# A fused adaLN attention and routed feed-forward kernel: first products by halves of the tokens, unread products in TensorE's waits, rows by free banks

**Profile.** The page is one execution under the profiler, slowest core; times in us unless marked ns, Lnnn a source line. Parts: engine busy times, 40 slices in busy tenths (PEclk is TensorE's granted clock), DMA queues, the critical chain, the costliest instruction groups (busy, mean ns, idle before and its releaser), DMA issues.

```text
span 232.7 us, 3286 instructions; the slowest of 8 cores (228.0 to 232.7 us)
## 1 busy us (share of the span) xinstructions
PE 213.1 (92%) x1172; PEld 112.6 (48%) x1172; DVE 169.6 (73%) x357; ACT 101.1 (43%) x135; POOL 162.1 (70%) x91
## 2 busy tenths in 40 slices
PE   7379999899999999999999899999999989999482
PEld 3177455545555454555445345544544544537151
DVE  0776687584998767766777869587867895387985
ACT  0458455644545563446335433652553356420030
POOL 4129444299869979786879779989979999970220
PEclk9979799999999999999999999999999999999978
DMA  5910000000000000000000000000000000000002
GB/s 99 241 25 0 0 4 0 0 3 2 0 0 4 0 1 3 1 0 0 3 1 0 0 3 1 1 0 4 0 0 3 2 0 0 3 0 1 0 0 90
DMA packets 5295, 2.88 MB, mean 12 GB/s; under 512 B 2920, under 2 KB 4768, under 8 KB 5280
## 3 DMA queue, kind: packets, MB, share of 16 engines
q1 hardware_dynamic: 3616, 2.55, 4.3%
q10 hardware_dynamic: 1664, 0.14, 0.6%
HBM read 2.13 MB, written 0.52 MB: 11 GB/s over the span
## 4 chain that ended last, share of the span: by engine, by line
PE 70%; DVE 16%; POOL 6%; DMA 3%; issue 2%; ACT 1%; SPq 0%; DVEq 0%; POOLq 0%; ACTq 0%
PE psum L1106 22%; PE psum L1087 14%; PE psum L1059 8%; POOL prob_sum L436 6%; DVE mx L751 5%; PE psum L1096 5%; DMA x_sb<-in_x 3%; PE psum L1120 3%; PE psum L1014 2%; PE psum L1114 2%; PE psum L1166 2%; PE psum L1031 1%; PE psum L1015 1%; PE psum L1008 1%; PE psum L1021 1%
## 5 line engine op out<-in xcount | busy, mean ns | idle before, releaser
L436 POOL TENSOR_TENSOR prob_sum<-prob_sum,probs 128x1024 f32<-128x1024 f32 x46 | 109.5, 2381 | 23.9 <-ACT probs L529 20.0
L751 DVE TENSOR_REDUCE mx<-psum 128x2 f32<-128x1024 f32 x64 | 78.0, 1222 | 31.1 <-PE psum L1059 30.4
L529 ACT ACTIVATE probs<-psum 128x1024 f32<-128x1024 f32 x64 | 62.5, 1023 | 68.7 <-PE psum L1096 68.2
L1106 PE MATMUL psum<-probs,v 128*64 128x512 f32 x256 | 62.2, 605 | 0.0
L1059 PE MATMUL psum<-k_hi,q_hi 64*128 64x512 f32 x128 | 29.5, 458 | 0.9 <-DVE mx L751 0.9
L1106 PEld LDWEIGHTS psum<-probs,v 128*64 128x64 f32 x256 | 15.4, 136 | 30.8 <-issue 24.7
L1087 PE MATMUL psum<-q_hi,k_hi 64*128 64x512 f32 x128 | 25.9, 400 | 0.4 <-DVE mx L751 0.4
L768 DVE RECIPROCAL rden<-den_sb 128x128 f32<-128x128 f32 x28 | 25.8, 934 | 0.3 <-ACT den_sb L508 0.3
L1087 PE MATMUL psum<-q_lo,k_hi 64*128 64x512 f32 x128 | 25.3, 390 | 0.0
L1087 PE MATMUL psum<-q_hi,k_lo 64*128 64x512 f32 x128 | 25.2, 389 | 0.0
L1096 PE MATMUL psum<-m_rows,minus 64*128 64x512 f32 x128 | 25.2, 388 | 0.0
(11 more groups left out here) (202 smaller groups left out, 246.3 us busy)
## 6 DMA issues: line engine op xcount, KB each, us to landing
x_sb<-in_x SPq DMA_DIRECT2D x2, 256.0 KB, 6.1
wmod_sb<-in_wmod SPq DMA_DIRECT2D x1, 384.0 KB, 7.6
w_stage<-in_w_v SPq DMA_DIRECT2D x1, 256.0 KB, 8.1
wo_sb<-in_w_out SPq DMA_DIRECT2D x1, 256.0 KB, 7.8
out<-x2b SPq DMA_DIRECT2D x2, 128.0 KB, 1.9
out<-w_stage SPq DMA_DIRECT2D x2, 128.0 KB, 1.8
m_rows<-mT SPq DMA_DIRECT2D x14, 2.0 KB
w_stage<-in_w_qk SPq DMA_DIRECT2D x1, 192.0 KB, 5.6
```

The lines of the kernel that those rows point to most:

```text
L436: G.tensor_tensor(total, so_far, probs[(n * JT + t) % RING][:], ALU.add).then_inc(summed, 1)
L529: A.activation(probs[j % RING][:], scores(j).rearrange("p k n -> p (k n)"), ACT.Exp, scale=SCALE).then_inc(exp_done, 1)
L751: V.tensor_reduce(mx2[:, i % 2, :, i // 2], rows_banks(r), AX, ALU.max).then_inc(rows_max, 1)
L1106: mm = T.matmul(ps_o[head * DH:(head + 1) * DH, :], v[:, t, h * DH:(h + 1) * DH], probs[j % RING][:, head * BANK:(head + 1) * BANK], start ...
```

**Timings so far.**

| | us |
|---|---|
| median of 3 runs | 233.56 (233.47 to 236.89) |
| the profiled execution, its own time | 234.53 |
| its span on the slowest core (core 4) | 232.7 |
| spans of the eight cores | 228.0 to 232.7 |
| TensorE matmuls busy | 213.1 (92%) |
| VectorE busy | 169.6 (73%) |
| GpSimd busy | 162.1 (70%) |
| ScalarE busy | 101.1 (43%) |
| share of the chain that ended last: TensorE, VectorE, GpSimd, DMA | 70%, 16%, 6%, 3% |

**Computes.**

```python
mod = (_silu(L0_c) @ L0_wmod).reshape(L0_c.shape[0], 6, 1, -1)
sa, ca, ga, sb, cb, gb = (mod[:, i] for i in range(6))
ga, gb = ...                               # sign kept, magnitude at least 0.25
h = _layernorm(x) * (1 + ca) + sa
q, k = split(h @ W_qk + b_qk)              # 8 heads of 64
v = h @ W_v + b_v
attn = softmax(q @ k.T * 64 ** -0.5)
x = x + ga * (_layernorm((attn @ v) @ W_out + b_out, gamma, beta) + h) * 2 ** -0.5
h = _layernorm(x) * (1 + cb) + sb
w = softmax(h @ gate_w.T); top 2 of 8 experts
x = x + gb * (h @ W_lin.T + b_lin + sum over the two: w * (h @ left[e]) @ right[e])
```

**Patch.** In the prologue, LayerNorm of x is split into two halves of the tokens, each with constants of its own; VectorE normalizes the first two tiles, ScalarE the other six. A tile is transposed once instead of twice, and both `h_hi` and `h_raw` are read from the same bank, in quarters of 256 tokens, ScalarE first. The first half's products, and the row steps 0 to 3 that need no other tokens, stand ahead of the second half's statistics, turning and products in the engines' queues. TensorE gets short products (`fill`) that nothing reads, at places where it waits. The modulation weights come in two loads, the later ones (with all loads behind them on that queue) issued once x has landed; the query/key bias comes in one load and is placed by four copies of ScalarE; a first exponential of ScalarE stands ahead of its wait for the conditioning vector. The value products and the two later products of the prologue use other banks, and the second of these (`qk_product(1)`) with its two readers on ScalarE moves behind the first columns and the first exponential.

```diff
@@ -99,9 +99,8 @@
         ps_rows, ps_rows2 = psum[:, 0:2, :], psum[:, 4:6, :]
         ps_o, ps_misc = psum[:, 6, :], psum[:, 7, :]
 
-        x_banks = [psum[:, 2, :], psum[:, 3, :]], [psum[:, 0, :], psum[:, 1, :]]
-        late_mods = psum[:, 2, :]
-        first_max = psum[:, 6, :]
+        late_mods, ybias_bank = psum[:, 5, :], psum[:, 7, :]
+        first_max = psum[:, 7, :]
         f_banks = [[psum[:, 0, :], psum[:, 1, :]], [psum[:, 3, :], psum[:, 4, :]]]
         small = psum[:, 0, 0:8 * IT]
         y_late = [psum[:, 3, :], psum[:, 4, :]]
@@ -109,17 +108,21 @@
         tw_bank = psum[:, 5, 0:P]
         warm_bank = psum[:, 5, :]
 
+        def x_bank(q, i):
+
+            return psum[:, 6 * q + i, 0:2 * P]
+
         def scores(j):
 
             return psum[:, 2 + j % 2 * 2:4 + j % 2 * 2, :]
 
         def v_bank(j):
 
-            return psum[:, (2 if j < IT else 6) + j % 2, :]
+            return psum[:, j if j in (2, 3) else 6 + j % 2, :]
 
         def qk_bank(p, k):
 
-            return psum[:, 4 + k, :] if p == 0 else psum[:, 6 + k, :] if (p, k) in LATER[:EARLY] else ps_misc
+            return psum[:, 2 + k % 2, :] if p == 0 else psum[:, 6 + k, :] if (p, k) in LATER[:EARLY] else ps_misc
 
         def rows_banks(r):
             return ps_rows2 if r < LEAD and r % 2 == 1 else ps_rows
...
@@ -323,7 +332,9 @@
         def _(sp):
             sp.dma_start(x_sb[:, tiles_at(0), :], x_tiles[:, tiles_at(0), :]).then_inc(x_landed[0], 16)
             sp.dma_start(x_sb[:, tiles_at(1), :], x_tiles[:, tiles_at(1), :]).then_inc(x_landed[1], 16)
-            sp.dma_start(wmod_sb[:], wmod).then_inc(wmod_landed, 16)
+            sp.dma_start(wmod_sb[:, FIRST_MODS], wmod[:, FIRST_MODS]).then_inc(wmod_landed, 16)
+            sp.wait_ge(x_landed[1], 16)
+            sp.dma_start(wmod_sb[:, LAST_MODS], wmod[:, LAST_MODS]).then_inc(wmod2_landed, 16)
             sp.dma_start(w_stage[:, W_PARTS[1]], w_v).then_inc(wv_landed, 16)
             sp.dma_start(wo_sb[:], w_out.rearrange("(g p) n -> p g n", p=P)).then_inc(wo_landed, 16)
             sp.dma_start(bv_sb[:], b_v).then_inc(wo_landed, 16)
@@ -387,11 +398,11 @@
 
             for i in range(2):
                 weights_low(i)
-            wait(pool, h_made, 2)
-            wait(pool, h_hi_made, 2)
+            first_low(0)
+            wait(pool, h_made, 4)
+            wait(pool, h_hi_made, 4)
             G.tensor_tensor(h_lo[:, tokens_at(1)], h_raw[:, tokens_at(1)], h_hi[:, tokens_at(1)].bitcast(F32), ALU.subtract).then_inc(h_lo_made[1], 1)
-            for i in range(2):
-                first_low(i)
+            first_low(1)
             weights_low(2)
             for i in range(2, 4 + EARLY):
                 first_low(i)
...
@@ -454,20 +466,27 @@
             A = nc.scalar
             act.dma_start(cT[:], c_col).then_inc(c_landed, 16)
             stage_pairs(act, W_PARTS[0], wqk_landed)
-            for to, of, first in ((bias_k, 1, 0), (bias_k, 0, 1), (bias_q, 0, 0), (bias_q, 1, 1)):
-                act.dma_start(to[head_rows(first), :], b_qk[head_rows(of), first::2], allow_slow_non_contiguous=True).then_inc(bias_landed, 16)
-
+            act.dma_start(bqk_sb[:], b_qk).then_inc(bias_landed, 16)
+
+            act.wait_ge(ident_made, 1)
+            A.activation(late_rden[:, 0:1], ident[:, 0:1], ACT.Exp)
             act.wait_ge(c_landed, 16)
             A.activation(sig[:], cT[:], ACT.Exp, scale=-1.0).then_inc(silu_exp, 1)
 
+            def place_bias():
+                act.wait_ge(bias_landed, 16)
+                for to, of, first in ((bias_k, 1, 0), (bias_k, 0, 1), (bias_q, 0, 0), (bias_q, 1, 1)):
+                    A.copy(to[head_rows(first), :], bqk_sb[head_rows(of), first::2]).then_inc(bias_made, 1)
+
             def split_w(i):
                 A.copy(w_hi[:, W_PARTS[i]], w_stage[:, W_PARTS[i]]).then_inc(w_hi_made, 1)
 
             def h_high(q):
 
-                wait(act, x_turned, q + 1)
                 wait(act, mod_made, 1)
-                A.activation(h_hi[:, tokens_at(q)], x_banks[0][q], ACT.Identity, scale=modT[:, CA:CA + 1], bias=modT[:, SA:SA + 1]).then_inc(h_hi_made, 1)
+                for i in range(2):
+                    wait(act, x_turned, 2 * q + i + 1)
+                    A.activation(h_hi[:, half_at(q, i)], x_bank(q, i), ACT.Identity, scale=modT[:, CA:CA + 1], bias=modT[:, SA:SA + 1]).then_inc(h_hi_made, 1)
 
             def first_high(k):
 
@@ -528,30 +547,36 @@
                 wait(act, cols_mm, j + 1)
                 A.activation(probs[j % RING][:], scores(j).rearrange("p k n -> p (k n)"), ACT.Exp, scale=SCALE).then_inc(exp_done, 1)
 
+            def scaled_rows(q):
+
+                wait(act, x_scaled, q + 1)
+                for k in range(2 if q == 0 else 0, IT):
+                    t = q * IT + k
+                    A.activation(xn[:, t, :], x_sb[:, t, :], ACT.Identity, scale=norm_x[q].rs[:, k:k + 1], bias=norm_x[q].rt[:, k:k + 1]).then_inc(xn2nd_made, 1)
+
+            scaled_rows(0)
             act.wait_ge(wqk_landed, 48)
             split_w(0)
+            h_high(0)
+            place_bias()
             act.wait_ge(wv_landed, 16)
             split_w(1)
-            act.wait_ge(x_scaled, 1)
-            for k in range(IT, JT):
-                A.activation(xn[:, k, :], x_sb[:, k, :], ACT.Identity, scale=norm_x.rs[:, k:k + 1], bias=norm_x.rt[:, k:k + 1]).then_inc(xn2nd_made, 1)
-            for q in range(HALVES):
-                h_high(q)
-            act.wait_ge(bias_landed, 64)
+            wait(act, bias_made, 4)
             first_high(0)
             full(0)
             full(1)
+            scaled_rows(1)
+            h_high(1)
             act.wait_ge(wrest_landed, 48)
-            split_w(2)
             first_high(2)
             first_high(3)
-            for i in range(2, 4):
-                full(i)
-            for i in range(EARLY):
-                for j in range(2 * i, 2 * i + 2):
-                    v_copy(j)
-                make_high(i)
-                full(4 + i)
+            split_w(2)
+            full(2)
+            full(3)
+            for j in range(IT):
+                v_copy(j)
+            make_high(0)
+            full(4)
             act.wait_ge(max_turned, 1)
             act.wait_ge(rows_zeroed, 2)
             A.copy(m_rows[0][0:1, :], first_max[0:1, :]).then_inc(first_m_made[0], 1)
@@ -560,6 +585,9 @@
                 n, part = divmod(g, IT)
                 for j in range(2 * g, 2 * g + 2):
                     exp_step(j)
+                    if j == 0:
+                        make_high(1)
+                        full(5)
                 if g == 0:
                     for j in range(IT, JT):
                         v_copy(j)
@@ -654,13 +682,18 @@
                 norm.last = own.n
 
             own.did(V.memset(ones[:], 1.0))
-            for q in range(HALVES):
-                dve.wait_ge(x_landed[q], 16)
-                moments(norm_x, x_sb[:, tiles_at(q), :], q * IT)
-
-
+            def x_moments(q, first, n):
+                moments(norm_x[q], x_sb[:, q * IT + first:q * IT + first + n, :], first, n)
+
+            def x_scale(q):
+                norm = norm_x[q]
+                own.settle()
+                V.scalar_tensor_tensor(out=norm.rt[:], in0=norm.mv[:, :, 0], scalar=-1.0, in1=norm.rs[:], op0=ALU.mult, op1=ALU.mult).then_inc(x_scaled, 1)
+
+            dve.wait_ge(x_landed[0], 16)
+            x_moments(0, 0, IT)
             for stage in range(STAGES):
-                inverse_std(norm_x, stage)
+                inverse_std(norm_x[0], stage)
                 if stage == 2:
                     dve.wait_ge(silu_exp, 1)
                     own.did(V.tensor_scalar(sig[:], sig[:], 1.0, None, ALU.add))
@@ -668,22 +701,22 @@
                     own.did(V.reciprocal(sig[:], sig[:]))
                 if stage == 6:
                     V.tensor_tensor(sig[:], sig[:], cT[:], ALU.mult).then_inc(silu_made, 1)
-            own.settle()
-            V.scalar_tensor_tensor(out=norm_x.rt[:], in0=norm_x.mv[:, :, 0], scalar=-1.0, in1=norm_x.rs[:], op0=ALU.mult, op1=ALU.mult).then_inc(x_scaled, 1)
-            dve.wait_ge(x_scaled, 1)
-            for k in range(IT):
-                V.tensor_scalar(xn[:, k, :], x_sb[:, k, :], norm_x.rs[:, k:k + 1], norm_x.rt[:, k:k + 1], ALU.mult, ALU.add).then_inc(xn1st_made, 1)
-
-
+            x_scale(0)
+            wait(dve, x_scaled, 1)
+            for k in range(2):
+                V.tensor_scalar(xn[:, k, :], x_sb[:, k, :], norm_x[0].rs[:, k:k + 1], norm_x[0].rt[:, k:k + 1], ALU.mult, ALU.add).then_inc(xn1st_made, 1)
             dve.wait_ge(mod_mm, 1)
             own.did(V.tensor_copy(modT[:, SA:GA], ps_misc[:, 0:GA]))
             own.settle()
             V.tensor_scalar(modT[:, CA:CA + 1], modT[:, CA:CA + 1], 1.0, None, ALU.add).then_inc(mod_made, 1)
+            dve.wait_ge(x_landed[1], 16)
+            x_moments(1, 0, 2)
 
             def make_h(q):
-                wait(dve, x_turned, q + 1)
```

(137 more changed lines are left out.)

**After the run.** Run time went down by 0.78%.

| | before | after |
|---|---|---|
| median of 20 runs each, us | 235.01 | 232.66 |
| after / before, 95% interval | | 0.9922 (0.9897 to 0.9948) |
| the profiled execution, its own time, us | 234.53 | 232.61 |
| its span on the slowest core, us | 232.7 (core 4) | 230.8 (core 3) |
| spans of the eight cores, us | 228.0 to 232.7 | 227.9 to 230.8 |

A forecast was written before the change was run, and what follows sets the result against it. The prediction took the slowest core's path to its first maximum row as setting the time, TensorE setting the pace afterwards; 2.7 to 3.1 us earlier there gave 233.56 - 2.8, about 230.8 us, range 228.6 to 232.9.

The forecast's parts named there:

- The first products could come 3 to 4 us earlier: Slowest core, start of TensorE's products: half the transposes, four statistics steps and a token wait removed, 3 to 4 us earlier.
- the 1.64 us between the two groups of statistics: LayerNorm on the slowest core: wait for the second half of the tokens (7.95 against 6.31), counted as removed.
- The first row maximum moves from 20.10 to about 17.4: VectorE on the slowest core: first row maximum at about 17.4 instead of 20.10 us, after the second half's constants.
- the 1.7 moved behind: VectorE: short steps for the second half's constants, some 1.7 us, behind the first products but before the first row maximum.
- The fillers should bring TensorE to full speed: TensorE, 20 to 25 us: fillers lift the 0.80 clock to full; VectorE then sets the pace, no additional gain.
- The fifth row maximum at about 24: VectorE, slowest core: waits for the second half's turning, scaling, low part and product; about 24 instead of 26.94 us.
- The last four again take 5.19 us: VectorE, slowest core: the last four row maxima run back to back in 5.19 us, as before.
- Cores whose input came early gain less, perhaps 1 us: Cores with early input: gain perhaps 1 us, but have up to 4.7 us of room; the slowest core sets the time.
- the forecast of 2.7 to 3.1 us at the first maximum row: Sum for the slowest core: first maximum row, 33.99 us before, comes 2.7 to 3.1 us earlier.

**Why the prediction got the direction right and the size wrong.**

The prediction was 230.8 us, 2.8 us less than the 233.56 that it started from (a ratio of 0.988). The measured ratio is 0.9922 (0.9897 to 0.9948), a gain of about 1.8 us, and the median of 20 runs, 232.66 us, lies 1.9 us above the forecast. About 1 us of that is gain that didn't come; the rest is the start, as the kernel before had a median of 233.56 in three runs and 235.01 in twenty. The direction held, and so did the first part of the mechanism, that the first half's products come earlier. What failed is the step on TensorE: with the short unread products (the fillers) it should run at full speed and VectorE should set the pace. On seven of eight cores it ran the second half's work at half speed, and VectorE waited for it.

**The main cause of the shortfall is TensorE's clock.** The change keeps the late modulation and bias products as they were, one column each, but they now stand ahead of the second half's transposes and products, sixteen instructions back to back. Behind them the granted clock fell from 1.00 to 0.50 on seven of eight cores and stayed there for 3.4 to 10.2 us, over the second half's products and into the value products. With the same products made 128 columns wide and the fillers left out, the clock stayed at 1.00 on every core from 8 to 30 us and the kernel took 230.31 us, against 232.70 for the changed kernel in the same series: 2.4 us, more than the 1.8 us that the change did bring.

The half clock isn't new, it moved. In the kernel before, it came on all eight cores between 9.5 and 12.9 us and lasted 3.4 to 6.8 us, in the prologue where TensorE waits for LayerNorm (core 4, where the clock is the third number from the end):

```profile
10.00:15.00 5.00, 2.48 (x13) 2.43 (x14) 3.89 (x15) 2.57 (x6) 1.95 (x2) 0.77 0.51 93
```

In the profiled execution the change gave the first half its full clock and lost the second half's.

**"The first products could come 3 to 4 us earlier": right, and a little more.** The two last low-part products of the first half began at 10.81 us on the slowest core after, 17.29 on the slowest core before:

```profile
17.29 0.63 PE L1021 MATMUL psum<-h_lo,w_hi 128*128 128x512 f32 x2
```

Those are different cores with different arrivals of the input; the statistics began at 4.28 and 6.31. Counted from the start of the statistics, the step shrank from 10.98 to 6.53 us, by 4.45. In the working, the 1.64 us between the two groups of statistics count as a wait; 0.87 of them are the first group itself and 0.77 the wait, and the earlier half clock isn't counted.

**"The first row maximum moves from 20.10 to about 17.4".** It came at 16.03 on the slowest core, but with tokens that landed 2.03 us earlier: counted from the statistics it came at 11.75 instead of 13.79 us, 2.0 us earlier where 2.7 were forecast (the working's own terms, 3 to 4 us less the 1.7 moved behind, give 1.3 to 2.3). On core 0, whose input was as late as the slowest core's before, it came at 17.08, about as forecast:

```profile
6.47 0.87 DVE L634 BATCH_NORM_STATS2 norm_x_st<-x_sb 128x6 f32<-128x128 f32 x4 [5.54 <-DMA x_sb<-in_x]
...
17.08 1.21 DVE L784 TENSOR_REDUCE mx<-psum 128x2 f32<-128x1024 f32 x1
...
24.64 4.62 DVE L784 TENSOR_REDUCE mx<-psum 128x2 f32<-128x1024 f32 x4 [1.57 <-PE psum L1100]
...
31.41 0.69 DVE L963 CAST m_rows<-psum 1x512 fp32r<-1x512 f32 x1 [0.34 <-PE psum L1112]
```

**"The fillers should bring TensorE to full speed": the step that failed.** The eleven fillers brought nothing: without them the kernel took 232.99 us, and the clock fell at the same place. They aren't free either: the last three stand ahead of the second half's products and are 1.9 us of the slowest core's chain, at half clock, and in the one trace without them the first maximum row came at a median of 30.2 us instead of 31.4, though the times of four runs show no gain. The one-column products did the damage. They were in the kernel before too, in two groups with row steps and two low-part products between them; the clock fell behind them on core 4, from 22.95 to 26.37 us, and on no other core:

```profile
18.68 0.95 PE L1192 MATMUL psum<-sig,wmod_sb 128*128 128x1 f32 x8
...
21.08 1.05 PE L1219 MATMUL psum<-bv_sb,wo_sb 128*128 128x1 f32 x8
...
23.11 0.63 PE L1032 MATMUL psum<-w_lo,h_hi 128*128 128x512 f32 x1
```

The prediction met that fall (a clock of 0.80 from 20 to 25 us) with fillers for waits. TensorE was busy 4.82 of those 5 us, so there was hardly a wait to fill. Why only core 4 was hit there, and whether it would be enough to part the two groups again without widening them, no run shows.

**"The fifth row maximum at about 24": the mis-sized term.** On the slowest core it came at 25.57, on the late core 0 at 24.64, on the one core that kept its clock at 22.43, and at 22.2 to 23.6 with wide products and no fillers. The forecast sum was 24 + 5.19 for the last four maxima + 1.86 to the first maximum row = 31.05 us; measured were 25.57 + 4.62 + 2.16 = 32.35, which is 1.64 us earlier than 33.99 and not 2.7 to 3.1. The slowest core's chain of work that ended last runs through TensorE all the way from 16.2 to 25.6 us: VectorE waited 2.68 us ahead of the fifth maximum, while TensorE made two low-part products, a value product and a row step at half clock (0.63 us or so for 512 columns instead of 0.40), after the second half's high-part products had been as slow.

**"The last four again take 5.19 us": they took 4.62.** After it, a little went the other way: from the end of the eighth maximum to the first maximum row it was 2.16 us (25.57 + 4.62 to 32.35) and not 1.86 (26.94 + 5.19 to 33.99), as a later product now stands ahead of the transposition of the maxima on TensorE.

**"Cores whose input came early gain less, perhaps 1 us": they gained nothing.** On the core with late input the forecast of 2.7 to 3.1 us at the first maximum row all but came about: 31.41 us on core 0, with a half clock of only 3.4 us, against 33.99 on the slowest core before (2.6 us, and 2.7 counted from the statistics). But the cores whose statistics began before 5 us wrote that row at a median of 31.40 us, against 31.46 before, and the median span of all cores is 229.9 us against 230.1. So the spans closed up, from 228.0 to 232.7 down to 227.9 to 230.8, and the time is now set by cores whose clock fell: core 3 had its first-half input parts ready first of all (10.06 us), had the longest half clock (10.2 us) and finished last. With wide products and no fillers cores of that kind wrote the row at a median of 29.46 us, 2.0 us earlier than before. That a core with late input gains as foreseen rests on one profiled execution, and there partly on luck with the clock: in another execution of the changed kernel the core with the latest input lost its clock twice, for 10.2 us in all, and was the slowest.

**A second, smaller loss that the prediction didn't have.** VectorE's short steps for the second half's constants took 1.25 and 1.19 us on the slowest core beside GpSimd's low parts of the value weights and of k, instead of 0.17; on each other core one step took 1.12 or 1.25. They lie on the slowest core's chain (12.4 to 14.8 us), so there they held up what follows by about 2 us. With the low part of k moved behind the second half's low part of h, the steps took 0.16 or 0.17 on the slowest core and the kernel 231.67 us, about 1 us less than the changed kernel in another series, with a clock that fell on five cores instead of seven. With the clock held, the same move brought nothing that the times could show (230.40 against 230.31 us), so its worth stays open. The Trainium skill, SBUF — State Buffer, section "Who interferes with whom", says that VectorE and GpSimd share a pair of ports as a lock, so that the later instruction waits for the whole of the earlier; the trace agrees, with 1.2 us beside a GpSimd instruction of 1.26.

**What to carry to other kernels.**

A gap in the clock isn't always a gap in the work: look at what TensorE ran before the granted clock fell, and at the columns of those products, before putting fillers anywhere. Products of one column that are bound by loading their weights (eight loads kept busy 1.0 of the 1.05 us) can be given 128 equal columns for nearly nothing (1.16 against 1.05 us for eight); here that did what eleven fillers didn't. And when the path is cut ahead of such a stretch, read the time core by core, counted from when each core's input landed: the one core that kept its clock showed what the rest were losing.

**What the runs showed of the hardware.**

In the changed kernel the clock of TensorE fell on core 3 at about 14.7 us though the engine had worked from 1.52 us on with no idle gap over 0.45 us, the last 1.4 us of it in one-column products. Without fillers and with those products wide it stayed at 1.00 through gaps of up to 1.09 us. The Trainium skill, TensorE: Matmul & The Clock Gate, section "HAM oscillation — how this bites in real kernels", ties the fall to idle gaps. For the fall behind the one-column products the trace disagrees: the gaps were short in both kernels, the width of the products decided, and the measurement replaces the rule. That doesn't clear gaps elsewhere: in the kernel before, the clock fell on all eight cores at 9.5 to 12.9 us, where TensorE had waited for up to 3.63 us on core 4 and 0.79 on core 5. The Trainium skill, TensorE: Matmul & The Clock Gate, section "What's actually happening", says that activity releases a clock that is throttled by default; the trace agrees in that the clock came back 3.4 to 10.2 us after it fell, while the second half's products and the value products ran.
